# Destination factors spread by TensorE, normalisation shared by ScalarE and GpSimd, and an own buffer for normalised rows

**Trace summary.** How to read it: one execution, slowest core, us unless ns; L and a number is a source line. 1 busy time by engine, 2 the same in 40 slices (tenths; PEclk the granted TensorE clock), 3 DMA queues, 4 the chain that set the end, 5 groups by cost and what they waited for, 6 DMA issues and landing times. The chain is left out here.

```text
span 989.5 us, 21976 instructions
## 1 busy us (share of the span) xinstructions
PE 879.3 (89%) x9529; PEld 738.3 (75%) x9529; DVE 701.2 (71%) x1261; ACT 621.4 (63%) x943; POOL 29.1 (3%) x47
## 2 busy tenths in 40 slices
PE   3389998799999999963999999999999995799996
PEld 2289997699995445423999999999999995444442
DVE  6277896499985000088999999999999994155555
ACT  4377676478783000086989898989898894334342
POOL 1211110000000000000000000000000000000000
PEclk9789998999999999985999999999999998799998
DMA  9699999921011010030001102010201001722420
GB/s 139 77 127 107 107 113 135 122 51 44 12 54 44 0 43 22 22 87 33 2 18 35 33 19 50 3 50 3 50 3 50 18 18 44 210 74 83 142 91 25
DMA packets 70655, 58.35 MB, mean 59 GB/s; under 512 B 8040, under 2 KB 66976, under 8 KB 70560
## 3 DMA queue, kind: packets, MB, share of 16 engines
q0 software_dynamic: 17024, 16.79, 18.2%
q1 hardware_dynamic: 53536, 40.18, 14.5%
HBM read 92.56 MB, written 14.72 MB: 108 GB/s over the span
## 5 line engine op out<-in xcount | busy, mean ns | idle before, releaser
L861 PE MATMUL hacc<-xh,uw 128*128 128x129 f16 x6144 | 367.3, 221 | 23.7 <-ACT uw L782 23.4
L861 PEld LDWEIGHTS hacc<-xh,uw 128*128 128x128 bf16 x6144 | 359.8, 98 | 31.6 <-ACT uw L782 27.3
L782 ACT ACTIVATE uw<-uw,kb 128x512 int16<-128x512 bf16 x512 | 327.6, 711 | 45.4 <-DVE uw L808 34.3
L609 PE MATMUL bank<-hx,w 128*128 128x129 f32 x2048 | 236.8, 280 | 28.7 <-DVE w L506 28.7
L609 PEld LDWEIGHTS bank<-hx,w 128*128 128x128 f32 x2048 | 236.2, 197 | 29.2 <-issue 16.6
L808 DVE TENSOR_TENSOR uw<-m16c,nrow 128x2048 bf16<-128x2048 uint16 x192 | 234.2, 1220 | 5.8 <-DMA nrow<-row_d 3.0
L506 DVE SCALAR_TENSOR_TENSOR w<-rel,scal,mask 128x1024 f32<-128x1024 f32 x128 | 163.0, 1281 | 50.2 <-ACT rel L325 30.8
L325 ACT ACTIVATE rel<-rrow,scal 128x1024 f32<-128x1024 f32 x128 | 156.3, 1237 | 65.9 <-DVE w L506 52.4
L616 PE MATMUL bank<-mask,h 128*128 128x512 fp8e4 x512 | 111.2, 379 | 0.0
L616 PEld LDWEIGHTS bank<-mask,h 128*128 128x128 f16 x512 | 50.2, 98 | 59.5
L817 DVE TENSOR_SCALAR uw<-uw,kb 128x512 int16<-128x512 bf16 x256 | 84.3, 350 | 4.5
(11 more groups left out here) (138 smaller groups left out, 508.0 us busy)
## 6 DMA issues: line engine op xcount, KB each, us to landing
mask<-in_adj_t POOLq DMA_DIRECT2D x32, 512.0 KB, 40.0
att_d<-att SPq DMA_DIRECT2D x64, 96.0 KB, 2.2
ag<-att_d SPq DMA_DIRECT2D x8, 768.0 KB, 6.4
hg<-h_d SPq DMA_DIRECT2D x16, 256.0 KB, 4.7
nrow<-row_d SPq DMA_DIRECT2D x8, 384.0 KB, 3.8
xs<-in_x SPq DMA_DIRECT2D x8, 256.0 KB, 4.1
rrow<-r_d SPq DMA_DIRECT2D x4, 512.0 KB, 9.0
xg<-in_x SPq DMA_DIRECT2D x4, 512.0 KB, 10.4
```

The costliest lines, as they stand in the source:

```text
L609: last = pe.matmul(acc[c % 2][it // PER][:, at:at + F1], w[:, k % SLW, it * P:(it + 1) * P], hx[:, j, 0:F1], start=j == 0 and it % PER == ...
L782: act.activation(uw[:, k, jt, :].bitcast(I16), uw[:, k, jt, :], ACT.Relu, bias=kb[:, k, j:j + 1]).then_inc(va_done, 1)
L861: last = pe.matmul(acc[c % 2][:, it, k * F1:(k + 1) * F1], uw[:, k, jt, it * P:(it + 1) * P], xh[:, k, j, part, :], start=j == 0 and k == ...
```

**Old kernel.**

| what | before |
|---|---|
| median of 3 runs | 991.3 us (990.38 to 991.72) |
| the profiled execution's own time | 991.38 us |
| its span in the trace | 989.5 us |
| TensorE, VectorE, ScalarE, GpSimd busy | 879.3, 701.2, 621.4, 29.1 us |
| line 609, products of the attention stage | 236.8 us busy, 2048 instructions |
| first and last product of line 609 | 52.25 us, 301 us |
| ScalarE's steps in the first stage, one group | four tiles normalised in 1.65 us, copy 0.59 us; 2.0 us from group to group |
| TensorE's steps in the first stage, one group | turning 0.66 us, products 1.15 us |
| `mask` loads | 32, issued from 12.8 us on |

**Task.**

```python
h = jnp.maximum(_layernorm(x, axis=-1), 0.0)
# first layer
h = h @ W.T
a_src = (h * attn_src).sum(axis=-1)
a_dst = (h * attn_dst).sum(axis=-1)
scores = a_src[None, :] + a_dst[:, None]
mask = (adj > 0).astype(h.dtype)
s = jnp.where(scores > 0, scores, ALPHA * scores) * mask
s = s - jnp.max(s, axis=1, keepdims=True)
e = jnp.exp(s) * mask
w = e / (jnp.sum(e, axis=1, keepdims=True) + 1e-08)
out = jax.nn.elu(w @ h)
x = x + out
h = jnp.maximum(_layernorm(x, axis=-1), 0.0)
# second layer: three attention heads and two gated cells on h, adj
x = x + second_layer(h, adj, ...)
```

**Patch.** Four things change in the front. The factors of the first chunk of destinations are spread by eight products of `rt0` with a matrix of ones and zeros (`sel`) into two PSUM banks (`wide`), from which ScalarE reads them; the other three chunks still go through `r_d`. In the first normalisation ScalarE takes two tiles of each group and GpSimd two, the ReLU moves into the copy, and the statistics come in two halves rather than four quarters. The second normalisation writes to a buffer of its own (`h1_of`: a part of `h2`, for the last chunk a part of `rel`), and the next load of `xg` waits for the store of x1 rather than for that of h1 and for `h2`. The first load of `xg` comes earlier and the load of the diagonal later; GpSimd issues three mask loads, not two, before the rest.

```diff
-            bank = [ps(f"bank{k}", [P, 512], front) for k in range(8)]
+            banks = ps("banks", [P, 8, 512], front)
+            bank = [banks[:, k, :] for k in range(8)]
+            wide = banks[:, 6:8, :].rearrange("p b i -> p (b i)")
...
+            h1_of = [h2[:, T - Q2:T, :, :].rearrange("p t s f -> p (t s f)").bitcast(F32)
+                     .rearrange("p (t f) -> p t f", f=F)] * (C1 - 1) + [rel[:, 0, :].rearrange("p (t f) -> p t f", f=F)]
...
-                    sp.dma_start(dn[:, :].unsqueeze(2), diag).then_inc(diag_in, 16)
+                sp.dma_start(xg[:, :, :], x_v[:, tiles8(0), :]).then_inc(xg_in, 16)
...
-                sp.wait_ge(h_done, NG)
+                sp.wait_ge(r_wide, 1)
                 sp.wait_ge(wa_done, 1)
-                factors(0)
                 factors(1)
-
-                sp.dma_start(xg[:, :, :], x_v[:, tiles8(0), :]).then_inc(xg_in, 16)
+                factors(2)
+
                 for c in range(C1):
                     sp.wait_ge(x1_ready, BANKS * (c + 1))
                     sp.dma_start(x1_d[:, tiles8(c), :], xg[:, :, :]).then_inc(x1_stored, 16)
-                    if c + 2 < C1:
-                        sp.wait_ge(rel_done, (c + 1) * T)
-                        factors(c + 2)
+                    if c == 1:
+                        sp.wait_ge(rel_done, 2 * T)
+                        factors(3)
                     sp.wait_ge(h1_ready, Q2 * (c + 1))
-                    sp.dma_start(h1_d[:, tiles8(c), :], xg[:, :, :]).then_inc(h1_stored, 16)
+                    sp.dma_start(h1_d[:, tiles8(c), :], h1_of[c]).then_inc(h1_stored, 16)
                     if c + 1 < C1:
-                        sp.wait_ge(h1_stored, 16 * (c + 1))
-                        sp.wait_ge(h2_ready, 2 * (c + 1))
+                        sp.wait_ge(x1_stored, 16 * (c + 1))
                         sp.dma_start(xg[:, :, :], x_v[:, tiles8(c + 1), :]).then_inc(xg_in, 16)
...
-                pool.wait_ge(x_in[NG - 1], 16)
-                for n in range(2):
+                def norm(q):
+                    pool.wait_ge(norm_ready, q // Q + 1)
+                    if q >= 2:
+                        pool.wait_ge(turned, q - 1)
+                    for k in range(2, Q):
+                        t = q * Q + k
+                        pool.tensor_scalar(h0[:, q % 2, k, :], xs[:, t, :], mean[:, t:t + 1], rstd[:, t:t + 1],
+                                           ALU.subtract, ALU.mult).then_inc(h0_pool, 1)
+
+                for q in range(Q):
+                    norm(q)
+                for n in range(3):
                     load_mask(pool, n)
+                for q in range(Q, NG):
+                    norm(q)
...
-                    for k in range(Q):
+                    for k in range(2):
                         t = q * Q + k
-                        act.activation(h0[:, q % 2, k, :], xs[:, t, :], ACT.Relu, bias=shift[:, t:t + 1],
-                                       scale=rstd[:, t:t + 1]).then_inc(h0_ready, 1)
+                        act.activation(h0[:, q % 2, k, :], xs[:, t, :], ACT.Identity, bias=shift[:, t:t + 1],
+                                       scale=rstd[:, t:t + 1]).then_inc(h0_act, 1)
...
-                        act.wait_ge(x1_stored, 16 * (c + 1))
-                    act.activation(xg[:, k, :], xg[:, k, :], ACT.Relu, bias=shift[:, t:t + 1],
+                        if c:
+                            act.wait_ge(h1_stored, 16 * c)
+                            act.wait_ge(h2_ready, 2 * c)
+                        if c == C1 - 1:
+                            act.wait_ge(w_done, C1 * T)
+                    act.activation(h1_of[c][:, k, :], xg[:, k, :], ACT.Relu, bias=shift[:, t:t + 1],
                                    scale=rstd[:, t:t + 1]).then_inc(h1_ready, 1)
...
-                    act.wait_ge(r_in[c % 2], 16 * (c // 2 + 1))
+                    if c:
+                        act.wait_ge(r_in[c % 2], 32 if c == 3 else 16)
+                    else:
+                        act.wait_ge(r_wide, 1)
...
-                        act.activation(rel[:, k % 2, :], rrow[:, c % 2, :], ACT.Relu,
+                        act.activation(rel[:, k % 2, :], rrow[:, c % 2, :] if c else wide, ACT.Relu,
...
+                pe.wait_ge(sel_ready, 2)
+                pe.wait_ge(r_copied, 1)
+                for t in range(Q2):
+                    last = pe.matmul(bank[6 + t // Q][:, t % Q * P:(t % Q + 1) * P], sel[:, t, :], rt0[:, :],
+                                     start=True, stop=True)
+                last.then_inc(r_wide, 1)
```

More of the change, by code:

```diff
@@ L143, in graph_layers @@
                 rt0 = sb("rt0", [T, P], F32, a_scope)
+                sel = sb("sel", [T, Q2, P], F32, a_scope)
             with ExitStack() as b_scope:
@@ L163, in graph_layers @@
             counted, var_ready, root_ready = sem("a_counted"), sem("a_var_ready"), sem("a_root_ready")
-            norm_ready, h0_ready, turned = sem("a_norm_ready"), sem("a_h0_ready"), sem("a_turned")
+            norm_ready, turned, sel_ready = sem("a_norm_ready"), sem("a_turned"), sem("a_sel_ready")
+            h0_act, h0_pool, r_wide = sem("a_h0_act"), sem("a_h0_pool"), sem("a_r_wide")
             h0t_ready, h_done, kept = sem("a_h0t_ready"), sem("a_h_done"), sem("a_kept")
-            ones_ready = sem("a_ones_ready")
+            warmed = sem("a_warmed")
             rowmax, allmax, exp_in, exp_out = sem("a_rowmax"), sem("a_allmax"), sem("a_exp_in"), sem("a_exp_out")
@@ L198, in _ @@
                 sp.dma_start(gwt[:, :, :], gat_w_t.rearrange("h g f -> g h f")).then_inc(weights_in, 16)
-                with nc.allow_non_contiguous_dma(reason="three short vectors, and a matrix's diagonal"):
+                with nc.allow_non_contiguous_dma(reason="three short vectors"):
                     sp.dma_start(ga[:, :], gat_a[:, 0:F, 0].rearrange("h f -> f h")).then_inc(weights_in, 16)
-                    diag = bass.AP(tensor=adj_t.tensor, offset=0, ap=[[N + 1, P], [P * (N + 1), T], [1, 1]])
-                    sp.dma_start(dn[:, :].unsqueeze(2), diag).then_inc(diag_in, 16)
+                sp.dma_start(xg[:, :, :], x_v[:, tiles8(0), :]).then_inc(xg_in, 16)
                 def factors(c):
@@ L219, in _ @@
                     sp.dma_start(x1_d[:, tiles8(c), :], xg[:, :, :]).then_inc(x1_stored, 16)
-                    if c + 2 < C1:
-                        sp.wait_ge(rel_done, (c + 1) * T)
-                        factors(c + 2)
+                    if c == 1:
+                        sp.wait_ge(rel_done, 2 * T)
+                        factors(3)
                     sp.wait_ge(h1_ready, Q2 * (c + 1))
-                    sp.dma_start(h1_d[:, tiles8(c), :], xg[:, :, :]).then_inc(h1_stored, 16)
+                    sp.dma_start(h1_d[:, tiles8(c), :], h1_of[c]).then_inc(h1_stored, 16)
                     if c + 1 < C1:
-                        sp.wait_ge(h1_stored, 16 * (c + 1))
-                        sp.wait_ge(h2_ready, 2 * (c + 1))
+                        sp.wait_ge(x1_stored, 16 * (c + 1))
                         sp.dma_start(xg[:, :, :], x_v[:, tiles8(c + 1), :]).then_inc(xg_in, 16)
+                with nc.allow_non_contiguous_dma(reason="a matrix's diagonal has no run"):
+                    diag = bass.AP(tensor=adj_t.tensor, offset=0, ap=[[N + 1, P], [P * (N + 1), T], [1, 1]])
+                    sp.dma_start(dn[:, :].unsqueeze(2), diag).then_inc(diag_in, 16)
                 for c in range(C):
@@ L242, in _ @@
                 pool.memset(b76[:, :], 76.0).then_inc(b76_ready, 1)
+                pool.memset(sel[:, :, :], 0.0).then_inc(sel_ready, 1)
                 pool.wait_ge(id_ready, 1)
@@ L248, in _ @@
                                    base=0, pattern=[[-1, P]], channel_multiplier=1).then_inc(off_ready, 1)
-                pool.wait_ge(x_in[NG - 1], 16)
-                for n in range(2):
+                pool.wait_ge(sel_ready, 1)
+                pool.affine_select(out=sel[:, :, :], in_=sel[:, :, :], compare_op=ALU.not_equal, fill=1.0,
+                                   base=0, pattern=[[-1, Q2], [0, P]], channel_multiplier=1).then_inc(sel_ready, 1)
+                def norm(q):
[9 more added lines that the diff above has]
+                for n in range(3):
                     load_mask(pool, n)
+                for q in range(Q, NG):
+                    norm(q)
                 pool.wait_ge(rowmax, 1)
@@ L254, in _ @@
                                           bass.bass_isa.ReduceOp.max).then_inc(allmax, 1)
-                for n in range(2, C1 * G1):
+                for n in range(3, C1 * G1):
                     load_mask(pool, n)
@@ L263, in root @@
                 def root(b):
+                    rows = slice(b * T // 2, (b + 1) * T // 2)
                     act.wait_ge(var_ready, b + 1)
-                    act.activation(std[:, tiles8(b)], var[:, tiles8(b)], ACT.Sqrt).then_inc(root_ready, 1)
+                    act.activation(std[:, rows], var[:, rows], ACT.Sqrt).then_inc(root_ready, 1)
```

(81 more changed lines are left out.)

**After the run.** Run time went down by 1.6%.

The changed kernel takes 975.62 us (median of 4 runs, 974.25 to 978.25) against 991.51 us for the kernel before; the ratio is 0.9843, with a 95% interval from 0.9819 to 0.9867. The profiled execution took 975.15 us, its span is 973.4 us, 16.1 us less than before.

A forecast was written before the change was run, and what follows sets the result against it. The prediction took TensorE to bound the attention stage; gains of 11 (start), 4.9 and 2 (holes) and 1 us (normalisation) sum to 19 us, so 972 us, between 964 and 980; faster by over 0.2%: 0.93.

The forecast's parts named there:

- the step that time taken from the start and from the holes of the attention stage reaches the end: Attention stage, bound by TensorE: time saved before its first product or in TensorE's waits should shorten the stage's end.
- the start: From factors in `rt0` at 36.1 us to ScalarE's first `rel`: begins near 38.6 instead of 49.5, 11 us gained.
- the second hole: TensorE's 7.3 us wait for the next `xg` load: most stays if one queue serves store and load in turn; 2 us gained.
- the statistics in halves: First normalisation: statistics in two halves start 2 us later, counted within its net gain of about 1 us.
- eight small products: TensorE's spreading of the first factors ahead of `rel`: 0.28 us each, about 2.3 us in all.
- The first normalisation: Before the attention stage: halving ScalarE's tiles gains little, as TensorE needs 1.8 us a group against 2.0; about 1 us gained.
- The feared price of GpSimd's tiles: First normalisation: GpSimd takes 2.5 us or more a tile, 24 us lost, 997 us; slower by over 0.2%: chance 0.04.
- The first hole: TensorE's 4.9 us wait in the attention stage, from ScalarE awaiting the x1 store: goes with an own buffer, 4.9 us gained.

**Why the prediction was near in its time and wrong in its terms.**

The prediction was 972 us, 19 us faster; measured were 975.6 us, 15.9 faster. The direction and the stage were right, and so was the step that time taken from the start and from the holes of the attention stage reaches the end: from the first product (52.25 to 49.99 us) 2.3 us were gained, from holes (12.2 to 2.9 us) 9.3, from a higher clock in the products (236.8 to 232.8 us busy) 4.0. That makes 15.6, the first product behind the stage comes 15.5 us sooner, and the span is 16.1 us shorter.

That the time came so near is in part luck, as the errors cancel. Start and normalisation together were forecast as 12 us and gave 2.3, so 9.7 too much was counted; the second hole gave 2.4 us more than counted, and the clock 4.0 us that the sum did not have.

**The main cause.** The gain comes mostly from the own buffer for the normalised rows, which takes two waits off the stage: ScalarE's for the store of x1, and that of the next `xg` load for the store of h1. With the rows written in place again, both waits back and all else as changed, the kernel took 987.97 us against 975.62. So 12.4 us hang on it. Spreading the first factors by TensorE is worth another 7.4 us (983.06 us without it), and GpSimd's share in the first normalisation, with the mask loads issued in its middle, takes 5.0 back (970.58 us with ScalarE alone and the loads 8 us earlier). The three make 14.8 us, near the 15.9 measured; the statistics in halves and the earlier first load of `xg` were not undone by themselves.

**The start, forecast as 11 us gained, gave 2.3.** This is the step that failed. The wait between the turned factors and the first `rel` did fall, from 13.4 to 4.0 us, against 2.5 forecast (the forecast's own terms, 36.1 and 2.3 us, make 38.4 and not its 38.6). TensorE's eight small products took 3.75 us, not 2.3: the trace has 16 instructions for them, 0.23 us each, where the prediction priced eight, and the granted clock was 0.50, that is 1.2 GHz, after 8.3 us in which TensorE had done one transposition of 0.39 us.

Most of the gain was lost ahead of that. The prediction took 36.1 us, when the factors were turned in the kernel before, as fixed. In the changed kernel that moment is 43.25 us. GpSimd also reduces the row maximum, on the path to the factors. Before, it had stood waiting for 19.4 us when the maximum came; now it normalises until 30.92 us and begins the reduction only 10.14 us later, 5.3 us after its input is ready. Two experiments, one run each, split that wait: with no mask load in flight it is 6.0 us, whether the loads come behind the reduction or land before the last normalisation ends; with three being fetched it is 9.3 to 10.1. With the loads issued ahead of the normalisation and GpSimd's share kept, the kernel took 971.51 us, so most of what the share cost hung on when the loads were issued. The wait begins with two MODIFY_POOL_CONFIG instructions of GpSimd's sequencer at 31.1 us; in the kernel before they stood at 14.8 us, hidden in its waiting. The Trainium skill, on the page "GPSIMD Engine Reference" (section 2.1, Instruction dispatch), says that the first call to a freshly loaded GpSimd kernel pays a load of about 6 us that shows as no instruction in the profile; the 5.99 and 6.04 us of these traces agree in size, and that code is what was loaded is not shown by them. Why loads in flight stretch the wait is open.

**The first normalisation, forecast as 1 us gained, lost 1.9** (33.88 to 35.74 us; the 2.3 us of the start already hold this). Without its GpSimd share the row maximum was ready at 35.53 us, with it at 34.85 to 35.74 in six kernels: the share gains 0.7 us at most. With it and without it TensorE waits 3 us for the second half's rows (3.06 and 2.96 us) and then shows no wait of note until the products of this stage are done. The statistics in halves, forecast to cost 2 us, put the first normalised tile 2.8 us later (14.21 against 11.42). The feared price of GpSimd's tiles did not come: eight took 6.3 us, 0.8 us each, where the forecast of a slower kernel needed 2.5 or more. What was dear was going on to the next kind of work, the reduction.

**The first hole, forecast as 4.9 us gained, gave 4.9.** ScalarE no longer waits for the store of x1.

**The second hole, 7.3 us with 2 counted, gave 4.4.** The prediction argued that a load issued right behind the h1 store lands no sooner if one queue serves them in turn. That the load is served behind the store is right: with the load issued ahead of the store the hole vanished and the kernel took 970.31 us. That it lands no sooner was wrong. Before, the load was issued when the store had landed, and from the issue of the store to the landing of the load it took 33.6 us (161.65 to 195.2). In the changed kernel it is issued 1.7 us behind the store, and it took 29.2 us (150.91 to 180.1). The store itself and the need for the rows both come some 10.5 us sooner, so the 4.4 us that lie between are what the hole lost. The page "DMA: Bandwidth & Descriptors" of the Trainium skill (Queues, rings and completion order) says that each DMA engine takes one ring's descriptors in order and goes round between the queues; this case's trace agrees with the order: of the store and the load the one issued first took 17 us and the other 28, whichever it was. The going round is not shown by it.

**The clock was not in the sum.** Each hole was followed by products at a granted clock below full speed (0.59 in the 6.6 us behind the first, 0.72 in the 7.3 us behind the second). With the holes back the products took 237.0 us, without them 232.8: some 4 us, nearly as much as the first hole itself.

**What to carry to other kernels.**

Giving an idle engine work is free only if that engine does nothing later on the critical path: look for its next instruction that others wait for, and at how long before its input the engine was already standing there. Here 19.4 us of standing hid 6 us that the engine needed before its reduction. A hole in TensorE's work here cost its length and the slower products behind it, so price both. When two transfers share a queue, issue first the one that is waited for.

**What the hardware showed that was not expected.**

- GpSimd needed 6.0 us between a `tensor_scalar` and a cross-partition reduction that itself took 0.38 us, and 9.3 to 10.1 us while mask loads it had issued were being fetched. Two MODIFY_POOL_CONFIG instructions of its sequencer stand at the start of that time. In the kernel before that time was hidden in 19.4 us of waiting.
- Eight small products, 16 instructions, took 3.75 us at a granted clock of 0.50, 0.23 us an instruction.
- Of two 512 KB transfers issued within 2 us on one queue, beside the mask loads, the first took 17 us and the second 28, in either order.
- A 512 KB store of x1 on SyncE's queue took up to 16.8 us beside the mask loads and 3.2 us once they were done.
